# A two-block vision tower: the mixture's up-projections as four 32-feature strips, in rounds of six experts

### What does this kernel compute?

```python
def _L0_ffn_ref(x, shared_up, shared_down, routed_up, routed_down, router_w):
    # 256 model features, 128 features an expert, 2 shared and 16 routed experts, top 4
    up_s = jnp.einsum('th,seh->tse', xt, shared_up)
    shared = jnp.einsum('tse,she->th', jax.nn.gelu(up_s, approximate=False), shared_down)
    probs = jax.nn.softmax(xt @ router_w.T, axis=-1)
    topk_p, topk_i = jax.lax.top_k(probs, TOP_K)
    gate = jnp.zeros_like(probs).at[jnp.arange(xt.shape[0])[:, None], topk_i].add(topk_p)
    up_r = jnp.einsum('th,reh->tre', xt, routed_up)
    act = jax.nn.gelu(up_r, approximate=False) * gate[:, :, None]
    routed = jnp.einsum('tre,rhe->th', act, routed_down)
    return (shared + routed).reshape(b, s, h)
```

### What was edited?

The up-projection of an expert is issued as four matmuls for each half of the model features, each with 32 stationary columns and its output on 32 partitions, so each in another quarter of the array's columns. Ups and downs no longer alternate: the ups of six experts come first, then the downs of the same six, and this three times.

```diff
--- before.py
+++ after.py
@@ -41,6 +41,9 @@
 BLOCK = 32
 
 
+STRIP = 32
+
+
 HC = P // HD
 HB = HC // 2
 
@@ -690,21 +693,21 @@
                 last = nc.tensor.matmul(a_bank[3][0:T, 0:ROUTED], xt[:, k], rt[:, k], start=k == 0, stop=k == C - 1)
             last.then_inc(router_full, 1)
 
-            def moe_up(e, then=None):
+            def moe_up(e):
 
                 g, j = divmod(e, PER_BANK)
                 _, n = UP_GROUPS[g]
                 wait_weight(f"moe_up{g}")
                 if e % 2 == 0 and e >= 6:
                     pe.wait_ge(moe_gelu, e // 2 - 2)
+                o = f_bank[e // 2 % 3][:, T * (e % 2):T * (e % 2 + 1)]
                 for k in range(C):
-                    last = nc.tensor.matmul(f_bank[e // 2 % 3][:, T * (e % 2):T * (e % 2 + 1)],
-                                            weight(f"moe_up{g}", k, n * P, slice(P * j, P * (j + 1))), xt[:, k],
-                                            start=k == 0, stop=k == C - 1)
-                    if e % 2 and k == C - 1:
-                        last.then_inc(moe_up_full, 1)
-                    if then is not None:
-                        moe_down(then, k)
+                    for q in range(P // STRIP):
+                        f = slice(P * j + STRIP * q, P * j + STRIP * (q + 1))
+                        last = nc.tensor.matmul(o[STRIP * q:STRIP * (q + 1)], weight(f"moe_up{g}", k, n * P, f), xt[:, k],
+                                                start=k == 0, stop=k == C - 1)
+                        if e % 2 and k == C - 1 and q == P // STRIP - 1:
+                            last.then_inc(moe_up_full, 1)
 
             def moe_down(e, c):
 
@@ -732,13 +735,11 @@
                 elif r >= 0 and (r % 2 or r == ROUTED - 2):
                     product.then_inc(routed_full, 1)
 
-            ahead = 3
-            for e in range(ahead):
-                moe_up(e)
-            for e in range(MOE):
-                if e + ahead < MOE:
-                    moe_up(e + ahead, e)
-                else:
+            batch = 6
+            for first in range(0, MOE, batch):
+                for e in range(first, first + batch):
+                    moe_up(e)
+                for e in range(first, first + batch):
                     for c in range(C):
                         moe_down(e, c)
```

### Where does the old version spend its time?

One profiled execution on the slowest core, in us unless ns is written; L12 is line 12 of the kernel. 1 busy time (PEld: TensorE's weight loads), 2 busy tenths in 40 slices (PEclk: granted clock), 3 DMA queues, 4 the chain that ended last, 5 costly groups with the idle time before them and its releaser, 6 DMA issues.

```text
span 128.2 us, 3044 instructions; the slowest of 8 cores (126.7 to 128.4 us)
## 1 busy us (share of the span) xinstructions
PE 116.6 (91%) x1173; PEld 102.6 (80%) x1173; DVE 67.6 (53%) x186; ACT 40.7 (32%) x116; POOL 30.4 (24%) x48
## 2 busy tenths in 40 slices
PE   6699688999999999989888999979999999999970
PEld 6697455889999999678777798758989899988960
DVE  0003473600564666748518578888667868652422
ACT  4005335234221115100101233644425456535310
POOL 8501300100144000107006400161180117225201
PEclk9999999999999999999999999999999999999997
DMA  2999999999999999999999762971001100000000
GB/s 55 228 286 289 324 334 322 327 359 327 336 333 335 350 275 234 234 254 424 337 302 334 282 259 75 342 324 51 6 0 37 40 0 0 5 0 0 0 5 23
DMA packets 7439, 25.79 MB, mean 201 GB/s; under 512 B 1349, under 2 KB 2457, under 8 KB 6145
## 3 DMA queue, kind: packets, MB, share of 16 engines
q1 hardware_dynamic: 7136, 25.33, 62.0%
q10 hardware_dynamic: 290, 0.28, 0.7%
HBM read 24.86 MB, written 0.07 MB: 194 GB/s over the span
## 4 chain that ended last, share of the span: by engine, by line
PE 71%; DVE 11%; issue 7%; DMA 4%; POOL 3%; ACT 1%; POOLq 0%; DVEq 0%; ACTq 0%
PE f_bank L930 8%; PE f_bank L955 7%; PE f_bank L701 5%; PE f_bank L556 5%; DMA scratch<-in_patches 4%; PE a_bank L543 4%; PE a_bank L724 3%; POOL rstd L467 3%; PE a_bank L665 3%; PE a_bank L906 3%; PE a_bank L584 2%; PE f_bank L543 2%; PE s_bank L724 2%; PE s_bank L858 2%; PE a_bank L890 2%
## 5 line engine op out<-in xcount | busy, mean ns | idle before, releaser
L467 POOL TENSOR_TENSOR rstd<-var_eps,minus_half 72x1 f32<-72x1 f32 x14 | 8.4, 603 | 81.5 <-DVE var_eps L1231 73.9
L930 PE MATMUL f_bank<-x,w 128*128 128x72 f32 x128 | 21.5, 260 | 0.2 <-ACT x L1162 0.2
L930 PEld LDWEIGHTS f_bank<-x,w 128*128 128x128 f32 x128 | 19.0, 191 | 1.4 <-issue 0.8
L556 PE MATMUL f_bank<-zeros 128*128 128x128 f32 x132 | 18.5, 292 | 1.5 <-DVE zeros L1266 1.1
L556 PEld LDWEIGHTS f_bank<-zeros 128*128 128x128 f32 x132 | 17.4, 206 | 2.8 <-DVE zeros L1266 1.1
L955 PE MATMUL f_bank<-w,hid 128*72 128x128 f32 x96 | 17.6, 274 | 0.0
L1174 ACT ACTIVATE hid<-f_bank,bias 128x72 f32<-128x72 f32 x32 | 10.2, 319 | 14.8 <-PE f_bank L930 14.5
L701 PE MATMUL f_bank<-xt,w 128*128 128x72 f32 x72 | 11.6, 257 | 0.0
L1229 DVE BATCH_NORM_STATS2 stats<-a_bank 72x6 f32<-72x256 f32 x4 | 1.7, 428 | 17.0 <-PE a_bank L665 7.3
L701 PEld LDWEIGHTS f_bank<-xt,w 128*128 128x128 f32 x72 | 10.4, 191 | 0.0
L955 PEld LDWEIGHTS f_bank<-w,hid 128*72 128x72 f32 x96 | 10.1, 145 | 0.0
(11 more groups left out here) (215 smaller groups left out, 227.9 us busy)
## 6 DMA issues: line engine op xcount, KB each, us to landing
w<-in_weights SPq DMA_DIRECT2D x10, 1024.0 KB, 21.2
w<-in_weights SPq DMA_DIRECT2D x6, 768.0 KB, 21.1
w<-in_weights SPq DMA_DIRECT2D x9, 512.0 KB, 17.4
w<-in_weights SPq DMA_DIRECT2D x11, 256.0 KB, 16.7
w<-in_residuals SPq DMA_DIRECT2D x5, 288.0 KB
w<-w SPq DMA_DIRECT2D x18, 36.0 KB
scratch<-in_patches ACTq DMA_DIRECT2D x1, 216.0 KB, 5.5
kc<-in_constants SPq DMA_DIRECT2D x1, 208.0 KB, 9.7
```

The lines of the kernel that those rows point to most:

```text
L467: nc.gpsimd.tensor_tensor(rstd[:, n:n + 1], var_eps[:, n:n + 1], minus_half[:], ALU.pow).then_inc(rstd_ready, 1)
L556: nc.tensor.matmul(o[:, 0:P], zeros[:], zeros[:], start=True, stop=True)
L930: product = nc.tensor.matmul(up_place(j), weight(f"e{e}_up", k, FF, slice(P * j, P * (j + 1))), x1[:, k], start=k == 0, stop=k == C - 1)
```

### How fast was the old version?

| what | before |
|---|---|
| time, median of 3 runs | 131.57 us (131.43 to 131.61) |
| profiled execution, slowest core | span 128.2 us on the page |
| that core in the trace queries | span 128.4 us (cores 126.7 to 128.4 us) |
| TensorE matmul busy | 116.6 us, 91% of the span |
| VectorE busy | 67.6 us, 53% |
| ScalarE busy | 40.7 us, 32% |
| mean granted TensorE clock, by core | 0.995 to 1.000 |

### Did it help?

The kernel now needs 7.3% more time.

| what | before | after |
|---|---|---|
| time, median | 131.57 us | 140.83 us (5 runs) |
| ratio of the times | | 1.0733 (95% interval 1.0689 to 1.0778) |
| slowest profiled core | span 128.4 us, clock 0.996 | span 139.2 us, clock 0.944 |
| first up record to the first record behind the mixture, that core | 14.7 us | 25.5 us |
| the same on all eight cores | 14.7 us on each | 20.0 to 25.5 us |

The ratios leave out executions in which the cores of one die ran at a lower granted clock, or which took over 1.5% longer than the fastest of their kernel; the medians hold them.

What follows compares the result with a forecast made beforehand. TensorE was taken to bound the mixture: ups 4.9, downs 7.8 and tile-shape changes 0.5 us make 13.2 us, 1.2 less. VectorE's tail grows by 0.2 us, so net gain about 1.0: 130.6 us, range 129.5 to 133.0 us.

Steps and rivals of the forecast that it cites:

- Strips side by side: Mixture's ups on TensorE: four column quarters run together, 17 ns a strip record, 36 ups in 4.9 us.
- Batching alone costs 1.9 us: Mixture on TensorE: ups and downs no longer alternating, without strips, take 16.3 us where alternating rounds take 14.4 us.
- Mixture at 13.2 us: TensorE's mixture: ups 4.9 us, downs 7.8 us, six tile-shape changes 0.5 us; 1.2 us less than before.
- VectorE's last additions end 0.2 us later behind the last down: Mixture's end: six downs take 2.6 us, VectorE's six additions 3.3, so its tail grows by 0.2 us.
- The later stages wait on this sum and move with it; no weight load held them.: Behind the mixture: later stages start earlier with its sum, not held by weight loads; net gain about 1.0 us.
- The strongest way to a slower time: Mixture's strips: only two column streams run together, 30 ns a record, mixture 17.0 us, 2.6 more, kernel 134.2 us.

### Why was the prediction wrong?

The kernel went from 131.57 to 140.83 us (ratio 1.0733), where 130.6 us was forecast, within 129.5 to 133.0. The main cause: TensorE ran out of instructions. The mixture had 720 weight-load and matmul instructions in place of 288, and while the weight loads keep the DMA engines full (share 0.98 to 1.05), the next 16 KB block of 256 instructions comes only about every 8 us. On the slowest core TensorE stood still for 3.39, 0.93 and 4.13 us, with no semaphore to wait for, 120 records apart (a record is a weight load and a matmul; with the wait instructions that is 255 and 256 instructions). An instruction packet of 16 KB ended 1.3 to 1.6 us before each stop did.

The 10.8 us that the mixture lost on that core (25.5 against 14.7 us) divide so: the work itself takes 13.1 to 13.5 us, 1.2 to 1.6 less than before, measured with idle DMA engines on the seven cores that had no stop; the stops add 8.45 us; the remaining 3.6 to 4.0 us is slow clock for the most part. The rows bear that last part out: 1.4 us on the second round's ups (3.11 against 1.71), 0.8 on the seven down records ahead of them (1.77 against 0.97), and smaller excesses up to the end.

Three runs show the cause. With the encoder's loads held back until the mixture was over, the same strips passed the second and third place without a stop on every core, and through the mixture the clock stayed at its upper level. With full blocks in place of strips but as many instructions, made up by small matmuls of zeros, the stops stood at the same records and the kernel took 140.4 us; without the small matmuls it took 134.7 us and had no stop in the mixture. With two 64-column strips in place of four, and so 432 instructions, the stops shrank to at most 0.5 us and the mixture took 13.2 to 14.0 us, less than before on every core; the kernel's ratio was 0.9932. Twelve idle waits behind each up of the kernel before told nothing: they became 216 instructions and slowed every round from 0.40 to 0.8 us, so that a block lasted 14.6 us.

The Trainium skill, "Runtime: NRT & Kernel Launch", section "Instruction fetch mechanics", says that an engine's instructions are refilled in 16 KiB blocks of 256, over a DMA queue of its own. The trace agrees on the block: 0.18 MB in 11 packets, and 255 and 256 instructions from stop to stop. The section calls the cost of crossing a block "mostly hidden"; here it was up to 4.13 us, and the measurement decides.

Point by point:

- **Strips side by side.** The forecast read from other tiled matmuls that four column quarters run together at 17 ns a record. Right: 15.6 ns. The Trainium skill, "TensorEngine Tiling (Array Packing)", section "Available Configurations", lists four tiles of 128x32; the trace agrees, as 15.6 ns is a quarter of the 60 ns or so of 72 columns.
- **Batching alone costs 1.9 us.** Right in kind, too large: with full blocks in rounds of six the mixture grew by 1.2 us, since up records in a row took (2.80-0.275)/23 = 0.110 us and not 0.118. The kernel lost more, 3.9 us by its ratio of 1.0296 (0.0296 x 131.57); a longer instruction stop and a lower clock in the next stage were seen on the slowest core.
- **Mixture at 13.2 us.** Right for the array: 13.1 to 13.5 us with idle DMA engines on the cores without a stop. Two 64-column strips come near it in the full kernel, 13.5 us on the slowest core.
- **VectorE's last additions end 0.2 us later behind the last down.** Nearly right where hardly a stop disturbs: 0.3 us with two 64-column strips (1.9 us against 1.6, from the first record behind the mixture).
- **"The later stages wait on this sum and move with it; no weight load held them."** Here is the step that failed: the sum priced the array and took the supply of TensorE's instructions under the weight loads as free, a term put at nothing without a reason. It cost 8.45 us of stops and most of the 3.6 to 4.0 us of slow clock. No load was waited for, but all of them together delayed the instructions. A sign stood in the trace before: a 1.04 us gap put down to "issue" in the attention block, behind two bursts of 72 short records, with the DMA share at 1.01, and 1.43 us behind the end of an instruction packet.
- **The strongest way to a slower time** was two streams at once instead of four, at 134.2 us. It did not happen; what happened was not among the ways named.

Open is when a block is asked for and where it waits: the trace has its packet, not the request. In the changed kernel the next packet started 5.2 and 6.3 us after work had resumed, and 1.6 us with the encoder's loads held back. That fits a request made when a block is begun and a wait among the weight loads; it does not show it.

### What carries over to other kernels?

Where a matmul is cut into smaller ones to use the array better, count the instructions beside the columns: here 256 of them could be had in about 8 us while weight loads filled the DMA engines, and a long stretch that uses them faster stops. Take the coarsest cut that reaches the pace: two 64-column strips ran a round's ups in 1.72 us where four 32-column strips took 1.71, and turned 7% slower into a kernel as fast as before or up to 1% faster. A gap under "issue" in a burst of short instructions with the DMA share near 1 is the sign; its recurrence at a fixed number of instructions, waits counted, tells it from a wait, and so does a packet of the instruction queue shortly before it ends.

### What was not expected of the hardware?

- Under full DMA load the blocks of 256 instructions let work resume 8.1 and 8.8 us apart on the slowest core. With idle engines a block was there in less than 4.5 us: the records ran from 41.08 past the place at 45.55 us unbroken.
- Work resumed 1.3 to 1.6 us after the end of the block's packet, at each of the three stops on the slowest core.
- A long stop can cost twice: the granted clock fell from 2.4 to 1.2 GHz after the array stood idle in a stop of 3.39 us, and 96 strip records then took 3.11 us instead of 1.71. After the stop of 0.93 us the next ups ran at full pace, and on another core the clock stayed up between a stop of 2.45 us and the next.
- Waits on a semaphore long reached are not free: 12 of them, 6 instructions in the trace, stretched a round of 0.40 us to about 0.8 us, some 67 ns an instruction.
